# Loading x transposed for pairs 3 to 7, norming it on VectorE, and moving the output bias out of the matmuls

### What does this kernel compute?

```python
q = layernorm(x)                     # mean and variance of each token over 512 features
ig, fg = gates(concat(q, ctx, ctx))  # 4 heads
D = exp(log_D - max_log_D)           # decay matrix from the gates, causal
C = (q @ ctx.T / sqrt(128)) * D      # each head
h = C / normalizer @ ctx
x = x + headnorm(h)
y = layernorm(layernorm(x))          # both norms follow one another; x + layernorm(x) is the residual
# attention on y with projections that use only the first 512, 256, 128, 64 features
# of the four quarters of the tokens, 8 heads, softmax over 256 keys
out = x_resid + attention(y) @ o_w.T + o_b
```

### What was edited?

For pairs 0 to 2 x is still normed by GpSimd and transposed by TensorE, but it is read from `xr` and the normed copy lies in the space of `prob`. For pairs 3 to 7 a transposed copy of x is loaded from a new input straight into `xq_t`. The statistics of all pairs come from `xr`; for pairs 3 to 7 the factor and the offset of each token are stored to DRAM and loaded back as rows on all 128 partitions (`rb`), and VectorE multiplies and adds them on `xq_t` in place, four chunks of 256 tokens at a time. `xr` has three buffers and is loaded once, in two halves. The bias is laid out in `o_bias` and added to the residual by VectorE (step `ob`, after `x12` and ahead of `o`), and the matmuls on `ones_r` are gone. GpSimd's step `rs` takes both inverse roots in one power instruction, and `xn` leaves out the columns that the second half of the tokens does not use. The ordered lists of all engines are written anew.

```diff
 GT = 32
+NXR = 3
+NATURAL = 3
...
-        x_in = sb("x_in", [P, G, D])
         stat = sb("stat", [P, G, 6])
         mv = sb("mv", [P, G, 2])
-        rstd = sb("rstd", [P, G])
-        x_off = sb("x_off", [P, G])
+
+        rc = sb("rc", [P, PB, 2, T])
+        rb = sb("rb", [P, PB, 2, S])
...
-        xr = [sb(f"xr{k}", [P, G, D]) for k in range(2)]
...
+        x_nat = [prob[:, p % 2].rearrange("p s u k -> p (s u k)").rearrange("p (g d) -> p g d", g=G) for p in range(NATURAL)]
...
         @block.sync
         def _(sp):
             def ldx(p, b):
-                if p > 1:
-                    q = 0 if p == 2 else p - 1
-                    sp.wait_ge(xqt_ready, 4 * q + 2 * b + 2)
-                sp.dma_start(x_of[p][:, b * T:(b + 1) * T], x_d[p, b]).then_inc(x_loaded[p % 2][b], 16)
+                wait(sp, stored[p % NXR], 48 * (p // NXR))
+                sp.dma_start(xr[p % NXR][:, b * T:(b + 1) * T], x_d[p, b]).then_inc(x_loaded[p % NXR][b], 16)
+
+            def ldxt(p, b):
+                wait(sp, c_ready, 8 * (p - 2) + NH * (b + 1) if p > 1 else 0)
+                sp.dma_start(xq_t[p % 2][:, :, b], xt_d[p, b]).then_inc(xt_loaded[p % 2][b], 16)
+
+            def rc_step(p, b):
+                sp.wait_ge(rc_ready, 2 * p + b + 1)
+                wait(sp, rb_loaded[b], 16 * (p - NATURAL - 1))
+                sp.dma_start(x_rows[p % 2][b].rearrange("k (t q) -> q k t", q=P), rc[:, b], allow_slow_non_contiguous=True).then_inc(rc_saved[b], 16)
+
+            def rb_step(p, b):
+                sp.wait_ge(rc_saved[b], 16 * (p - NATURAL + 1))
+                wait(sp, xq_ready, 2 * (p - NATURAL) - 1 + b if p > NATURAL else 0)
+                sp.dma_start(rb[:, b], x_rows[p % 2][b].partition_broadcast(P)).then_inc(rb_loaded[b], 16)
...
-            def ldxr(p):
-                wait(sp, stored[p % 2], 48 * (p // 2))
-                sp.dma_start(xr[p % 2][:], xr_d[p]).then_inc(xr_loaded[p % 2], 16)
...
-                pool.tensor_scalar(x_off[:, g], mv[:, g, 0], -1.0, 0.0, ALU.mult, ALU.add)
-                own.link(rsqrt(rstd[:, g], mv[:, g, 1], EPS_X, T))
-                pool.tensor_tensor(x_off[:, g], x_off[:, g], rstd[:, g], ALU.mult).then_inc(x_scaled, 1)
+                wait(pool, rc_saved[b], 16 * (p - NATURAL))
+                if 0 < p <= NATURAL:
+                    pool.wait_ge(xnat_ready, 2 * p - 1 + b)
+                pool.tensor_scalar(rc[:, b, 1], mv[:, g, 0], -1.0, 0.0, ALU.mult, ALU.add)
+                own.link(rsqrt(rc[:, b, 0], mv[:, g, 1], EPS_X, T))
+                pool.tensor_tensor(rc[:, b, 1], rc[:, b, 1], rc[:, b, 0], ALU.mult).then_inc(rc_ready, 1)
 
             def xq_step(p, b):
-                pool.wait_ge(x_scaled, 2 * p + b + 1)
-                for g in range(b * T, (b + 1) * T):
-                    ins = pool.tensor_scalar(x_of[p][:, g], x_of[p][:, g], rstd[:, g:g + 1], x_off[:, g:g + 1], ALU.mult, ALU.add)
-                ins.then_inc(xq_ready, 1)
+                pool.wait_ge(rc_ready, 2 * p + b + 1)
+                wait(pool, xqt_ready, 4 * (p - 1))
+                for t in range(T):
+                    g = b * T + t
+                    ins = pool.tensor_scalar(x_nat[p][:, g], xr[p][:, g], rc[:, b, 0, t:t + 1], rc[:, b, 1, t:t + 1], ALU.mult, ALU.add)
+                ins.then_inc(xnat_ready, 1)
...
             def rs(p):
+
                 pool.wait_ge(x1_ready, 2 * p + 2)
                 wait(pool, x12_ready, 2 * p)
-                own.link(rsqrt(r1[:], mv1[:, :, 1], EPS_X, G))
-                own.link(pool.tensor_tensor(rtmp[:], r1[:], r1[:], ALU.mult))
-                own.link(pool.tensor_tensor(rtmp[:], rtmp[:], mv1[:, :, 1], ALU.mult))
-                own.link(rsqrt(r2[:], rtmp[:], EPS_FFN, G))
-                pool.tensor_scalar(rp1[:], r1[:], 1.0, 1.0, ALU.mult, ALU.add)
-                pool.tensor_tensor(r2[:], r2[:], r1[:], ALU.mult)
-                own.link(pool.tensor_scalar(rtmp[:], mv1[:, :, 0], -1.0, 0.0, ALU.mult, ALU.add))
-                pool.tensor_tensor(off1[:], rtmp[:], r1[:], ALU.mult)
-                pool.tensor_tensor(off2[:], rtmp[:], r2[:], ALU.mult).then_inc(rs_ready, 1)
+                pool.tensor_scalar(r12[:, 0], mv1[:, :, 1], 1.0, EPS_X, ALU.mult, ALU.add)
+                own.link(pool.tensor_scalar(r12[:, 1], mv1[:, :, 1], 1.0 + EPS_FFN, EPS_X * EPS_FFN, ALU.mult, ALU.add))
+                r = r12[:].rearrange("p k g -> p (k g)")
+                own.link(pool.tensor_tensor(r, r, minus_half[:, 0:2 * G], ALU.pow))
+                pool.tensor_scalar(rp1[:], r12[:, 0], 1.0, 1.0, ALU.mult, ALU.add)
+                own.link(pool.tensor_scalar(neg_mean[:], mv1[:, :, 0], -1.0, 0.0, ALU.mult, ALU.add))
+                pool.tensor_tensor(off12[:, 1], neg_mean[:], r12[:, 1], ALU.mult)
+                pool.tensor_tensor(off12[:, 0], neg_mean[:], r12[:, 0], ALU.mult).then_inc(rs_ready, 1)
+                pool.wait_ge(rs_ready, p + 1)
 
             def xn_step(p, b):
-                pool.wait_ge(rs_ready, p + 1)
                 wait(pool, n_ready, 2 * p)
-                if p == 0:
-                    pool.wait_ge(xqt_ready, 8)
+                g = b * T
+                pool.tensor_scalar(xn_a[:, b], xr[p % NXR][:, g], r12[:, 1, g:g + 1], off12[:, 1, g:g + 1], ALU.mult, ALU.add)
+                g += 1
+                pool.tensor_scalar(xn_b[:, b], xr[p % NXR][:, g, 0:P], r12[:, 1, g:g + 1], off12[:, 1, g:g + 1], ALU.mult, ALU.add).then_inc(xn_ready, 1)
+
+            def x12(p, b):
+                pool.wait_ge(xn_ready, 2 * p + b + 1)
                 for g in range(b * T, (b + 1) * T):
-                    ins = pool.tensor_scalar(xn[:, g], xr[p % 2][:, g], r2[:, g:g + 1], off2[:, g:g + 1], ALU.mult, ALU.add)
...
+            def xq_step(p, b):
+                dve.wait_ge(xt_loaded[p % 2][b], 16 * ((p - NATURAL) // 2 + 1))
+                dve.wait_ge(rb_loaded[b], 16 * (p - NATURAL + 1))
+                v = xq_t[p % 2][:, :, b]
+                own.link(dve.tensor_tensor(v, v, rb[:, b, 0].unsqueeze(1).broadcast_to([P, C, S]), ALU.mult))
+                dve.tensor_tensor(v, v, rb[:, b, 1].unsqueeze(1).broadcast_to([P, C, S]), ALU.add).then_inc(xq_ready, 1)
...
+            def ob(p):
+                dve.wait_ge(x12_ready, 2 * p + 2)
+                if p == 0:
+                    dve.wait_ge(bias_in, N_BIAS)
+                for v, part in ((xr[p % NXR][:, 0:G:T], o_bias[:, 0:D]), (xr[p % NXR][:, 1:G:T, 0:P], o_bias[:, D:D + P])):
+                    n = own.mark(dve.tensor_tensor(v, v, part.unsqueeze(1).broadcast_to(list(v.shape)), ALU.add))
+                biased[p] = n
+
             def o(p, k):
                 src = bank.filled(("o", k), p)
-                dve.wait_ge(x12_ready, 2 * p + 2)
+                own.after(biased[p])
                 e = 1 - k
                 for b in range(PB):
-                    dst = xr[p % 2][e * TE:(e + 1) * TE, b * T, 0:D >> e]
+                    dst = xr[p % NXR][e * TE:(e + 1) * TE, b * T, 0:D >> e]
                     ins = dve.tensor_tensor(dst, dst, src[b * TE:(b + 1) * TE, 0:D >> e], ALU.add)
                 if k == 0:
                     for half in range(2):
                         w = P >> half
-                        dst = xr[p % 2][half * TE:(half + 1) * TE, 1:G:T, 0:w]
+                        dst = xr[p % NXR][half * TE:(half + 1) * TE, 1:G:T, 0:w]
                         ins = dve.tensor_tensor(dst, dst, src[half * TE:(half + 1) * TE, S:2 * S].rearrange("p (b n) -> p b n", b=PB)[:, :, 0:w], ALU.add)
                 ins.then_inc(o_added, 1)
 
-            steps = dict(xs=xs, lsg=lsg, scan=scan, sx=sx, ustat=ustat_step, tail_a=tail_a, cen=cen, nrm=nrm, x1s=x1s, s=s_step, pn=pn, o=o, gw=gw, bias=bias)
+            steps = dict(xs=xs, xq=xq_step, lsg=lsg, scan=scan, sx=sx, ustat=ustat_step, tail_a=tail_a, cen=cen, nrm=nrm, x1s=x1s, s=s_step, pn=pn, ob=ob, o=o, gw=gw, bias=bias)
             for (what, *args), p in order("vector"):
                 steps[what](p, *args)
...
+            def queries_and_keys(p, b):
+                if p < NATURAL:
+                    pe.wait_ge(xqt_ready, 4 * p + 2 * b + 2)
+                else:
+                    pe.wait_ge(xq_ready, 2 * (p - NATURAL) + b + 1)
+                pe.wait_ge(kx_loaded[p % 2][b], 16 * (p // 2 + 1))
 
...
                 pe.wait_ge(a_ready, 2 * p + 2)
                 weight_loaded(p, 3)
-                if p == 0:
-                    pe.wait_ge(bias_ready, 1)
-                    pe.wait_ge(dve_zeros, 1)
                 e = 1 - k
                 n = D >> e
-                mm(dst[:, 0:n], ones_r[:], ob_r[:, 0:n], True, False)
                 w = slice(e * P, (e + 1) * P)
                 inputs = [a0[:, w], a1[:, w], a23[:, 0], a23[:, 1]][0:C >> e]
                 for c, tokens in enumerate(inputs):
-                    ins = mm(dst[:, 0:n], tokens, wo[:, c, 0:n], False, c == len(inputs) - 1)
```

(105 more changed lines are left out.)

162 lines of the change are left out of this document (63 added, 99 removed).

### What does the profiler show before the change?

The page is one execution under the profiler, slowest core; times in us unless marked ns, Lnnn a source line. Parts: engine busy times, 40 slices in busy tenths (PEclk is TensorE's granted clock), DMA queues, the critical chain, the costliest instruction groups (busy, mean ns, idle before and its releaser), DMA issues.

```text
span 468.4 us, 9253 instructions
## 1 busy us (share of the span) xinstructions
PE 440.6 (94%) x3070; PEld 332.8 (71%) x3070; DVE 286.6 (61%) x836; ACT 293.9 (63%) x801; POOL 253.6 (54%) x434
## 2 busy tenths in 40 slices
...
DMA packets 49620, 55.51 MB, mean 119 GB/s; under 512 B 2276, under 2 KB 35108, under 8 KB 49573
## 3 DMA queue, kind: packets, MB, share of 16 engines
...
HBM read 46.46 MB, written 8.45 MB: 117 GB/s over the span
## 4 chain that ended last, share of the span: by engine, by line
PE 75%; POOL 9%; DVE 8%; issue 2%; DMA 2%; ACT 2%; DVEq 0%; ACTq 0%; POOLq 0%
PE gen L769 58%; PE attn L769 7%; PE gen L922 5%; PE gen L780 2%; DVE xr L596 2%; DVE um L583 2%; POOL x_off L422 1%; POOL u_rs L444 1%; DMA mb<-m_rows 1%; POOL xn L465 1%; DVE stat L602 1%; POOL x_in L429 1%; POOL r L417 1%; DMA x_in<-in_x 1%; POOL prob L478 1%
## 5 line engine op out<-in xcount | busy, mean ns | idle before, releaser
L478 POOL TENSOR_SCALAR prob<-prob,p_inv 128x256 f32<-128x256 f32 x128 | 63.1, 513 | 91.4 <-DVE p_inv L617 91.3
L612 DVE TENSOR_REDUCE neg_max<-attn 128x4 f32<-128x1024 f32 x32 | 39.0, 1220 | 60.6 <-PE attn L769 60.5
L737 ACT ACTIVATE prob<-attn,neg_max 128x256 f32<-128x256 f32 x128 | 59.0, 489 | 10.7 <-DVE neg_max L612 10.5
L769 PE MATMUL gen<-n,wk 128*128 128x256 f32 (+1 forms) x320 | 61.3, 339 | 0.0
L769 PE MATMUL gen<-wv,n 128*128 128x512 f32 x128 | 60.6, 596 | 0.0
L769 PE MATMUL gen<-vx,mb 128*128 128x129 f32 x384 | 52.9, 277 | 2.1 <-DVE mb L542 2.0
L769 PEld LDWEIGHTS gen<-n,wk 128*128 128x128 f32 x320 | 49.2, 191 | 7.5 <-issue 3.9
L769 PEld LDWEIGHTS gen<-vx,mb 128*128 128x128 f32 x384 | 48.0, 192 | 5.8 <-issue 3.1
L643 ACT ACTIVATE prob_t<-gen 128x512 f32<-128x512 f32 x64 | 37.9, 602 | 19.5 <-PE gen L922 19.2
L542 DVE SCALAR_TENSOR_TENSOR mb<-gen,mb 128x384 f32<-128x384 f32 x56 | 30.9, 554 | 30.5 <-PE gen L769 23.4
L643 ACT ACTIVATE um<-gen 128x258 f32<-128x258 f32 x64 | 24.7, 391 | 34.5 <-PE gen L769 34.0
...
## 6 DMA issues: line engine op xcount, KB each, us to landing
...
```

What stands on the lines that cost most here:

```text
L478: ins = pool.tensor_scalar(prob[:, b, s, u], prob[:, b, s, u], p_inv[:, b, j, u, i:i + 1], 1.0, ALU.mult, ALU.mult)
L612: dve.tensor_reduce(neg_max[:, b, j].rearrange("p u i -> p (u i)"), attn[n % 2][:].rearrange("p u (i k) -> p u i k", i=2), AX.X, ALU.max, ...
L737: ins = act.activation(prob[:, b, 2 * j + i, u], attn[n % 2][:, u, i * S:(i + 1) * S], ACT.Exp, bias=neg_max[:, b, j, u, i:i + 1], accum_o ...
L769: return pe.matmul(dst, lhs, rhs, start=first, stop=last, skip_group_check=True)
```

### How long did it take before?

| what | value |
| --- | --- |
| device time, median of 3 (range) | 472.81 us (469.79 to 473.43) |
| the profiled execution's own time | 470.15 us |
| span of the profiled execution | 468.4 us |
| TensorE matmul busy | 440.6 us, 94% |
| VectorE busy | 286.6 us, 61% |
| ScalarE busy | 293.9 us, 63% |
| GpSimd busy | 253.6 us, 54% |
| chain of waits, share of TensorE / GpSimd / VectorE | 75% / 9% / 8% |
| HBM read, written | 46.46 MB, 8.45 MB |

### What did the forecast say?

The prediction took TensorE to bound the kernel where the change acts: 472.8 us, less 25 for TensorE work that goes, plus 7 for VectorE and the way through DRAM, gives 455 us, between 444 and 467.

### Faster or slower?

Slower: a run takes 10.7% more time than it did.

The changed kernel takes 521.51 us in the median of four runs (520.64 to 523.05), against 471.53 us for the kernel before beside it: a ratio of 1.1072, with a 95% interval of 1.1038 to 1.1106. It is slower by 50 us; the forecast was 455 us.

A forecast was written before the change was run, and what follows sets the result against it.

The forecast's parts named there:

- one sum of 7 us for VectorE and for the way through DRAM: Charge of 7 us for VectorE's norming and bias work holding TensorE at times, and for the DRAM way, started early.
- The strongest way to the other side: Third residual buffer free too late before the last five pairs' gates: 35 us back, 483 us; slower by over 1%: 0.08.
- 25 us were taken from busy time: On TensorE, 80 transposes of pairs 3 to 7 (12.5 us) and 32 bias matmuls (12.4 us) come off nearly whole.
- VectorE's added passes: On VectorE, 20 norm passes of 1024 columns, 27 us, plus bias passes, 14 us: some 41 us on top of 287.

### Why was the prediction wrong?

**The main cause is the store of factors and offsets to DRAM in pieces of 4 bytes.** For each sequence from the fourth pair on, VectorE can norm the transposed x only when the factors and offsets have gone to DRAM and come back as rows. The store names each of its 512 values by itself. In the changed kernel it lands 11.2 us after its issue in the median (8.4 to 11.9), for 2 KB. With the 16 bytes of each partition written in one piece it lands in 2.0 us and the kernel takes 474.8 us instead of 521.5: 46.7 of the 50 us of the loss. (Apart from the store only the order of the values in the rows differs.) The DMA page of the Trainium skill, "DMA: Bandwidth & Descriptors", says under "Rules for kernel authors" that a non-contiguous last dimension becomes one descriptor per element; the packets on the pages agree, with 3,840 fewer under 512 bytes for ten stores, 384 for each.

**How 2 KB cost 50 us.** VectorE, TensorE and the sync engine each work off their lists in order. VectorE stood 46.1 us in front of the row loads, and the statistics and products that TensorE needs from it stood behind. TensorE stood 31.6 us in front of the gates. The sync engine held the row load, and for pairs 3 and 5 the second store too, until the first store had landed (62.5 us of waiting in all); issuing those two stores together gave back 7.6 us. The norming itself was not what was slow: with the flat store, VectorE does the same passes and no gate waits for them.

**The step that failed: one sum of 7 us for VectorE and for the way through DRAM.** The forecast charged 7 us in all for VectorE's added work and for taking the factors through DRAM, since the new order starts that way early. That overlap did not hold, and it was not checked against a duration: store, row load and norming took 126.04 to 155.61 us for pair 3 alone, 30 us, and TensorE waited 31.6 us at the gates. A duration was to be had. The kernel before takes the gate maxima through DRAM too, and the chain of its waits shows 1.30 us for a store of `g_rows` (8 KB, written in rows of 1 KB) and 5.79 us for the load back on all partitions. What that trace could not show is the price of a store value by value; the kernel before has none. The order did have room for a short store: in 256 pieces of 8 bytes it lands in 3.9 us, and the kernel takes 476.9 us, near the 474.8 us of the flat store. For 11 us it had none.

**The strongest way to the other side had the right shape, the wrong reason and too small a size.** It put 35 us on a residual buffer that comes free late, 483 us. The buffer does stand in the chain: with the wait for it taken out and the scattered store kept, the kernel took 502.3 us, 19.2 us less. But with the buffers as they are and a flat store it takes 474.8 us, so the buffer alone does not hold the gates.

**The gain was too large too: 25 us were taken from busy time.** This was for the 80 transposes and the 32 bias matmuls that go from TensorE. Matmuls overlap, so a group's busy time is not what its removal gives. In the kernel before, four transposes between other matmuls take a place of 0.44 us, as in these lines of its TensorE timeline (start us, us, engine, line, count):

```profile
143.21 0.60 PE L780 MATMUL gen<-ident,x_in 128*128 128x128 f32 x4
143.65 0.60 PE L922 MATMUL gen<-ident,prob 128*128 128x128 f32 x4
144.08 0.60 PE L780 MATMUL gen<-ident,x_in 128*128 128x128 f32 x4
144.52 1.88 PE L769 MATMUL gen<-wv,n 128*128 128x512 f32 x4
```

From one start to the next it is 0.44 us, 0.11 us a transpose, while each group alone shows 0.60 us. The 80 transposes that went are 8.8 us, not 12.5, and the bias matmuls are 4.6 us, not 12.4, by the last `o` step of 5.57 us with them and 5.00 us without. The gain to be had was some 13 us, an estimate from these two distances. The page "Perfetto Trace Analysis" of the Trainium skill says at its head, and again under "Identifying the Most-Contended Engine", that matmul busy time is a bad measure of how close a kernel is to its roofline, because matmuls are pipelined; of what removing matmuls gives it does not speak there. This trace agrees on the overlap, 0.60 us shown for 0.44 us from start to start. Not even the 4.6 us were seen by themselves: with the bias moved alone, on the kernel before, the time rose from 471.3 to 474.7 us.

**The clock was not forecast and is mostly a consequence.** While TensorE waits for a gate its granted clock falls to 0.50, the 1.2 GHz level. These are two stretches of the kernel after, at the gate of pair 4 (us, busy time of each engine, clock, DMA share, GB/s):

```profile
196.00:202.40 6.40, 0.04 (x4) 0.07 (x6) 4.25 (x5) 0.00 (x0) 0.00 (x0) 0.81 0.10 41
202.40:206.40 4.00, 4.00 (x18) 1.09 (x20) 3.22 (x7) 2.27 (x9) 2.12 (x3) 0.50 0.02 4
```

After 6.4 us with almost no matmul, the next 4 us run at 0.50. With spare matmuls in the waits the gate matmuls were back at 593 ns from a median of 1061 ns, and the kernel took 517.0 us, 4.5 us less than without them. That is what the clock was seen to cost; as spare matmuls can also delay a gate, it may be somewhat more. With the flat store and no spare work the waits at the gates are gone, and the mean granted clock is 0.993, where it was 0.945.

**What was right.** VectorE's added passes were estimated at 41 us and measure 24.6 + 10.1 + 3.5 = 38 us (norming, and the wide and the narrow bias passes), and with all of them in, the flat store alone brings the time to 474.8 us. What stays open is why the kernel with the flat store, with an estimated 13 us less for TensorE, is still 3.5 us slower than before: TensorE idles 35.9 us in it against 27.8, 6.4 us of that for the second norm on GpSimd (0.7 before), and its busy time falls by 4.2 us only. Which of the rewritten lists' parts that comes from was not tried.
